# Softmax attention: the step's job ahead of both heads' transposes

## The chip, the cores and the metric

One core of one Trainium2 chip runs the whole program. The metric is the time on the device in microseconds (us), lower is better. Three runs of the kernel before took 1442.78, 1443.08 and 1447.5 us, so the median is 1443.08 us.

## The reference, cut to what matters

The program is a stack of six layers on a tensor x of 2 x 1024 tokens x 128 features: feed-forward, a decay attention, feed-forward, a mixture of experts, the softmax attention that this change touches, and a mixture of experts again. The touched layer is this one (B = 2, S = 1024, 16 heads of 64):

```python
qkv = jnp.einsum('bsm,qhdm->bqhsd', x, W_qkv)
qk = qkv[:, :2, :, :, :rope_dim]
qk_rot = qk * cos + _rotate_half(qk) * sin
qkv = qkv.at[:, :2, :, :, :rope_dim].set(qk_rot)
Q, K, V = (qkv[:, 0], qkv[:, 1], qkv[:, 2])
scores = jnp.einsum('bhqd,bhkd->bhqk', Q, K)
scores = jnp.where(causal, -jnp.inf, scores) / sqrt(DK)
attn = jax.nn.softmax(scores, axis=-1)
out = jnp.einsum('bhqk,bhkd->bhqd', attn, V)
out = out.transpose(0, 2, 1, 3).reshape(B, S, H * DK)
return jnp.einsum('bsh,dh->bsd', out, W_o)      # added to x
```

## The kernel before

`softmax_attention_phase` works on 8 pairs of heads (`PAIRS`). For a pair it runs 16 steps: batch 0 and then batch 1, and in each the 8 blocks of 128 query rows in the order 7, 0, 6, 1, 5, 2, 4, 3 (`ORDER`). Block i sees i + 1 blocks of keys. So steps alternate between large ones (i of 4 or more) and small ones. I call the 8 steps of one batch of one pair a half, and its steps s0 to s7: s0, s2, s4, s6 are large, s1, s3, s5, s7 small. There are 16 halves. The first pair and the last are written out, and the six between run in a loop with the same body.

The steps overlap. In a step that starts with scores of step n, TensorE (PE) issues, in this order:

- the scores of step n, both heads (L1129), and their causal mask (L1134);
- the output product of step n - 3, probabilities times v (L1166, `PV_LAG` 3);
- the transposes of step n - 2 of the first head (L1148, `turn(..., 0)`, `TURN_LAG` 2): one for each block of keys, so s0 to s7 turn 5, 4, 8, 1, 7, 2, 6 and 3 blocks a head;
- a job (`JOBS`): in s0 to s3 one of the four projections to q and k of the next half (L1107, three matmuls), in s4 and s5 half of the projection to v (L1112), in s6 and s7 half of the output projection of the previous half (L1175);
- the transposes of the same step of the second head (`turn(..., 1)`).

What runs off PE in a step:

- VectorE (DVE): the row maxima (L1298 for each head of a large step, L1303 for both of a small one), the reciprocals (L1307), its share of the copies of transposed blocks (L1212), the copy of the head's output (L1312), and in small steps the two pending jobs: `take_job(n - 1)` right after the maxima and the reciprocal, `take_job(n)` at the step's end. A job on DVE is either L1281 and L1282 (products with the rotation tables, and the swap of halves, which releases the buffer) or L1272 (adds the output projection to x).
- ScalarE (ACT): in a large step exp of the first head, the copy of the first quad, exp of the second head, the copy of the second head's first quad, then the scaling of step n - 1. In a small one both exps, then the copy, then the scaling. exp is L1236, a copy is L1217, the scaling L1228. It also takes the v jobs out (L1217).
- GpSimd (POOL): the scaling of the second head (L1074), and the second half of the rotation (L1064, L1067).

Two buffers set the order around the change. `turned` has two quads of up to four transposed blocks, even and odd. In a large step every head fills the even and then the odd one, so the second head's first transposes wait until ACT has copied the first head's even quad (`copied[0]`). In a small step the first head fills the even one and the second head the odd one. `projected` is a single buffer: a job on PE waits until the job of the step before has been taken out of it (`projection_copied`). Every engine runs its list in program order, and every wait is on a semaphore.

A half whose job list isn't full: in the first half s6 and s7 have no job, and in the last half s0 to s5 have none. In the first half s0 and s1 have no transposes.

Of the kernel before, what the change touches and what calls it, by code (L numbers as in the profile page):

```python
# [31 lines left out]
def token_tile(xT, t):  # L32

    per = T // P
    return xT[:, t // per, 1 + P * (t % per):1 + P * (t % per + 1)]
# [864 lines left out]
def softmax_attention_phase(nc, s, d, tag):  # L900
# [8 lines left out]
    TURN_LAG, PV_LAG = 2, 3  # L909
# [12 lines left out]
    with ExitStack() as ctx:  # L922
# [41 lines left out]
        def job_at(n):  # L964
            kind, number = JOBS[n % PHASE]
            return kind, number, n // PHASE

        def jobs_before(p, n):
            return p * N + (NJ - 2 + n) if not (isinstance(p, int) and p == 0 and n < PHASE) else NJ + n

        def half_of(p, n):
            return p * 2 + (n // PHASE + 1)

        def mixes(p, before, n):

            phase = n // PHASE
            return (p, 0) if phase == 1 else (before, 1)
# [8 lines left out]
        def iterations(p):  # L986
            return range(N if p is not None else PV_LAG + 1)

        def lagging(p, before, n, lag):
            if n >= lag:  # L990
                return (p, n - lag) if p is not None else (None, None)
            return (before, n - lag + N) if before is not None else (None, None)

        def has_job(p, n):
            kind, number, phase = job_at(n)
            if p is None:
                return False
            if isinstance(p, int) and p == 0 and kind == "mix" and phase == 0:
                return False
            return not (isinstance(p, int) and p == PAIRS - 1 and kind != "mix" and phase == 1)  # L1000

        def before_job(p, n):

            if isinstance(p, int) and p == PAIRS - 1 and n >= PHASE:
                return jobs_before(p, n) - NJ
            return jobs_before(p, n)
# [87 lines left out]
        def _(pe):  # L1094
            def project(half, b, kind, number, jobs, pair):
                if kind == "rope":
                    pe.wait_ge(w_split, pair + 1)
                else:
                    pe.wait_ge(v_loaded, pair * 16 + 16)
                if not (isinstance(jobs, int) and jobs == 0):  # L1100
                    pe.wait_ge(projection_copied, jobs)
                if kind == "rope":
                    kk, which = UNITS[number]
                    if isinstance(half, int) and half < 2:
                        pe.wait_ge(x_split, 2 * b + kk + 1)
                    for number, (w, x) in enumerate(((w_hi, x_hi), (w_hi, x_lo), (w_lo, x_hi))):
                        mm = pe.matmul(projected[:, :], w[:, which, :], x[:, 2 * b + kk, :], start=(number == 0),  # L1107
                                       stop=(number == 2))
                    mm.then_inc(proj_done, 1)
                else:  # L1110
                    for j in range(TPC):
                        mm = pe.matmul(projected[:, P * j:P * j + P], token_tile(s.xT, TB * b + TPC * number + j),  # L1112
                                       w_in[:, 2, :], start=True, stop=True)
                    mm.then_inc(v_done, 1)

            def scores(p, n):
                b, i = STEPS[n]
                if n % PHASE == 0:
                    pe.wait_ge(rope_done, p * (2 * NU) + (b * NU + NU))
                if large(n):  # L1120
                    pe.wait_ge(exp_done, p * (2 * N) + (2 * n + EXP0))
                else:
                    pe.wait_ge(exp_done, p * (2 * N) + (2 * n - 1 + EXP0))
                cols = P * (i + 1)
                for at in range(0, cols, 512):
                    upto = min(at + 512, cols)
                    for head in range(2):
                        base = score_at(n, head)
                        pe.matmul(score[:, base + at:base + upto], q[OWN[head], b, P * i:P * i + P], k[OWN[head], b, at:upto],  # L1129
                                  start=True, stop=(upto < cols), skip_group_check=True)  # L1130
                for part in range(2):
                    for head in range(2):
                        lo = score_at(n, head) + P * i + DK * part
                        mm = pe.matmul(score[:, lo:lo + P - DK * part], s.mask_l[OWN[head], part, :],  # L1134
                                       s.mask_r[OWN[head], part, DK * part:P], start=False, stop=(part == 1),
                                       skip_group_check=True)
                        if part == 1:
                            mm.then_inc(score_done, 1)

            def turn(p, n, of_head):  # L1140
                for z, head, lo, hi in QUADS[n]:
                    if head != of_head:
                        continue
                    if lo == 0:
                        pe.wait_ge(scaled[head], p * N + (n + 1))
                    pe.wait_ge(copied[z % 2], p * (NQ // 2) + (z // 2 + COPIED0))
                    for kb in range(lo, hi):
                        mm = pe.transpose(turned[:, z % 2, P * (kb - lo):P * (kb - lo) + P],  # L1148
                                          prob[:, n % NPROB, head, P * kb:P * kb + P], s.ident[:, :])
                    mm.then_inc(turned_done, 1)  # L1150

            def times_v(p, n):
                b, i = STEPS[n]
                if n % PHASE == 0:
                    if b:
                        pe.wait_ge(projection_copied, jobs_before(p, NJ - 1) + 1)
                    elif isinstance(p, int) and p == 0:
                        pe.wait_ge(projection_copied, NJ)
                    else:
                        pe.wait_ge(projection_copied, p * N + (NJ - 2 - N + PHASE + NJ))  # L1160
                pe.wait_ge(head_copied, p * N + (n + HEAD0))
                for z, head, lo, hi in QUADS[n][-2:]:
                    pe.wait_ge(copied[z % 2], p * (NQ // 2) + (z // 2 + 1 + COPIED0))
                for kb in range(i + 1):
                    for head in range(2):
                        mm = pe.matmul(out[OWN[head], :], v[:, TB * b + kb, OWN[head]],  # L1166
                                       probT[:, n % NTURNED, head, P * kb:P * kb + P], start=(kb == 0), stop=(kb == i))
                mm.then_inc(pv_done, 1)

            def mix(pair, b, g, jobs):  # L1170
                pe.wait_ge(w_out_loaded, pair * 16 + 16)
                pe.wait_ge(head_copied, pair * N + (PHASE * (b + 1) + HEAD0))
                pe.wait_ge(projection_copied, jobs)
                for j in range(TPC):
                    mm = pe.matmul(projected[:, P * j:P * j + P], headT[:, TB * b + TPC * g + j, :], w_out[:, :],  # L1175
                                   start=True, stop=True)
                mm.then_inc(mixed_done, 1)
# [6 lines left out]
            def steps(p, before):  # L1184
                for n in iterations(p):
                    if p is not None:
                        scores(p, n)
                    pair, m = lagging(p, before, n, PV_LAG)
                    if m is not None:
                        times_v(pair, m)  # L1190
                    turns, m_turn = lagging(p, before, n, TURN_LAG)
                    if m_turn is not None:
                        turn(turns, m_turn, 0)
                    if p is not None and has_job(p, n):
                        kind, number, phase = job_at(n)
                        if kind == "mix":
                            mix(*mixes(p, before, n), number, before_job(p, n))
                        else:
                            project(half_of(p, n), 1 - phase, kind, number, before_job(p, n), p + phase)
                    if m_turn is not None:  # L1200
                        turn(turns, m_turn, 1)
                if p is None:
                    for g in range(2):
                        mix(before, 1, g, LAST_JOBS + g)
# [770 lines left out]
```

## Time and profile before

The page of the profiled execution and the views of its trace give:

| | before |
|---|---|
| profiled execution | 1442.23 us |
| span in the trace | 1440.5 us |
| median of three runs | 1443.08 us |
| softmax attention, first scores to last output product | 584 to 1207 us |
| one half of it (from the second head's transposes of one s4 to those of the next) | 762.66 to 801.14 us |
| busy over the whole span | PE 1240.3 us (86%), DVE 1016.9 (71%), ACT 848.4 (59%), POOL 598.3 (42%) |

A row of the timeline has the start in us from the span's start, the duration in us, the engine, the line, the operation, what is written and read with its shape, and how many instructions are merged in the row; in brackets stands how long the engine sat idle before it and who ended that. Ends of matmuls are modelled and overlap the next start by a little, so lengths on PE are best read from start to start. A fp32 matmul other than a transpose shows as two instructions.

### The profile page before, as it was taken

To read this page: it belongs to the slowest core of one execution; us is meant where nothing else is said; L and a number is where in the kernel's file an instruction comes from. 1 tells how busy PE (TensorE), PEld (TensorE's weight loads), DVE (VectorE), ACT (ScalarE), POOL (GpSimd) and SP (SyncE) were. 2 spreads that over 40 slices of the span, in tenths; PEclk is the share of its full clock that TensorE was granted. 3 is DMA by queue.
4 is the path that set the end of the run, shared out by engine and by line. 5 is a ranking of instruction groups with operands and counts; after the bars stand their busy time and mean duration, and the time that the engine had idled before them with its cause. 6 is when DMAs were issued, how large, how long until landed. Compare 5 with 4: busy or idle time off the path is not lost. (4 is left out here: it accounts for less than half of the span.)

```text
span 1440.5 us, 28052 instructions
## 1 busy us (share of the span) xinstructions
PE 1240.3 (86%) x9088; PEld 908.8 (63%) x9088; DVE 1016.9 (71%) x2104; ACT 848.4 (59%) x1640; POOL 598.3 (42%) x593
## 2 busy tenths in 40 slices
PE   3776389787999995789999999999999986999998
PEld 2633345475677773566666666676666664677776
DVE  4745768667799996566666666666666655699997
ACT  2434235254777783465666666666666663687775
POOL 1224443143344431554445454555555523154441
PEclk9978679888999997899999999999999998999999
DMA  4000000000233320000000000000000000133322
GB/s 158 1 0 1 0 2 2 1 1 8 107 111 115 115 97 23 4 3 5 5 1 7 0 7 0 7 0 5 2 5 2 2 3 1 67 113 117 109 109 66
DMA packets 18487, 49.88 MB, mean 35 GB/s; under 512 B 2514, under 2 KB 9042, under 8 KB 14418
## 3 DMA queue, kind: packets, MB, share of 16 engines
q1 hardware_dynamic: 18420, 49.01, 9.8%
q8 instruction: 39, 0.64, 0.2%
q14 instruction: 28, 0.23, 0.1%
HBM read 47.67 MB, written 1.33 MB: 34 GB/s over the span
## 5 line engine op out<-in xcount | busy, mean ns | idle before, releaser
L1236 ACT ACTIVATE layer_prob<-layer_score,layer_neg_max 128x1024 f32<-128x1024 f32 (+7 forms) x256 | 189.0, 742 | 210.4 <-DVE layer_neg_max L1298 148.9
L1074 POOL TENSOR_TENSOR layer_prob<-layer_prob,layer_inverse 128x1024 f32<-128x1024 f32 (+7 forms) x128 | 146.9, 1148 | 299.7 <-DVE layer_inverse L1307 299.7
L1212 DVE COPY layer_probT<-layer_turned 128x384 f32<-128x384 f32 (+1 forms) x192 | 93.0, 484 | 172.6 <-PE layer_turned L1148 172.6
L1148 PE MATMUL layer_turned<-ident,layer_prob 128*128 128x128 f32 x1152 | 177.2, 282 | 35.3 <-ACT layer_probT L1217 32.3
L1675 ACT ACTIVATE layer_h<-layer_up,raw 128x512 f32<-128x512 f32 x272 | 184.3, 681 | 33.0 <-PE layer_up L1561 22.7
L1705 DVE TENSOR_TENSOR layer_gated<-layer_h,layer_gate 128x512 f32<-128x512 f32 x210 | 174.0, 839 | 14.2 <-DMA layer_gate<-layer_gate_rows 10.1
L1148 PEld LDWEIGHTS layer_turned<-ident,layer_prob 128*128 128x128 f32 x1152 | 125.7, 141 | 78.6 <-ACT layer_probT L1217 39.1
L1715 DVE TENSOR_TENSOR layer_h_lo<-layer_gated,layer_h_hi 128x512 fp32r<-128x512 f32 x210 | 171.1, 815 | 0.0
L1653 ACT ACTIVATE layer_h_hi<-layer_gated 128x512 fp32r<-128x512 f32 x210 | 131.8, 629 | 56.6 <-DVE layer_gated L1705 53.5
L1129 PE MATMUL layer_score<-layer_k,layer_q 64*128 64x512 f32 (+3 forms) x768 | 160.9, 524 | 2.5 <-ACT layer_prob L1236 2.4
L1166 PE MATMUL layer_out<-layer_probT,layer_v 128*64 128x128 f32 x2304 | 154.0, 278 | 9.6 <-ACT layer_probT L1217 5.2
L1298 DVE TENSOR_REDUCE layer_neg_max<-layer_score 128x1 f32<-128x1024 f32 (+3 forms) x128 | 124.6, 1015 | 32.6 <-PE layer_score L1134 32.6
L1166 PEld LDWEIGHTS layer_out<-layer_probT,layer_v 128*64 128x64 f32 x2304 | 123.7, 136 | 21.6 <-issue 6.5
L1559 PE MATMUL layer_up<-layer_n_hi,layer_w_hi 128*128 128x512 f32 x272 | 121.9, 448 | 2.3 <-DVE layer_n_lo L1792 1.0
L1501 POOL TENSOR_TENSOR layer_w_hi<-raw,layer_zeros 128x256 fp32r<-128x256 f32 x68 | 70.0, 1029 | 122.0 <-DMA raw<-in_experts 122.0
L1217 ACT ACTIVATE layer_probT<-layer_turned 128x512 f32<-128x512 f32 (+1 forms) x192 | 104.1, 542 | 22.5 <-PE layer_turned L1148 22.3
L1560 PE MATMUL layer_up<-layer_n_lo,layer_w_hi 128*128 128x512 f32 x272 | 107.8, 396 | 0.0
L1561 PE MATMUL layer_up<-layer_n_hi,layer_w_lo 128*128 128x512 f32 x272 | 107.7, 396 | 0.0
L1129 PEld LDWEIGHTS layer_score<-layer_k,layer_q 64*128 64x128 f32 x768 | 64.2, 188 | 57.8 <-issue 47.4
L1228 ACT ACTIVATE layer_prob<-layer_prob,layer_inverse 128x1024 f32<-128x1024 f32 (+7 forms) x128 | 99.5, 778 | 0.0
L1582 PE MATMUL layer_acc<-layer_h_hi,layer_w_hi 128*128 128x512 f32 x238 | 97.2, 408 | 1.9 <-DVE layer_h_lo L1715 1.4
L1584 PE MATMUL layer_acc<-layer_h_hi,layer_w_lo 128*128 128x512 f32 x238 | 93.3, 392 | 0.0
(240 smaller groups left out, 2453.8 us busy)
## 6 DMA issues: line engine op xcount, KB each, us to landing
layer_gate<-layer_gate_rows SPq DMA_DIRECT2D x30, 1024.0 KB, 4.6
raw<-in_experts SPq DMA_DIRECT2D x34, 257.0 KB, 2.7
rope<-in_rope SPq DMA_DIRECT2D x1, 2048.0 KB, 8.3
layer_w_in<-in_attn_in SPq DMA_DIRECT2D x8, 128.0 KB, 2.0
out<-x SPq DMA_DIRECT2D x1, 1024.0 KB, 5.1
layer_w_in<-in_attn_in SPq DMA_DIRECT2D x8, 64.0 KB, 1.7
layer_w_out<-in_attn_out SPq DMA_DIRECT2D x8, 64.0 KB, 1.7
maa_w<-in_maa_w SPq DMA_DIRECT2D x1, 320.0 KB, 7.9
```

The costliest lines, as they stand in the source:

```text
L1074: pool.tensor_tensor(row, row, inverse[:, n, 1:2].to_broadcast([P, P * (STEPS[n][1] + 1)]), ALU.mult).then_inc(scaled[1], 1)
L1129: pe.matmul(score[:, base + at:base + upto], q[OWN[head], b, P * i:P * i + P], k[OWN[head], b, at:upto], start=True, stop=(upto < cols), s ...
L1148: mm = pe.transpose(turned[:, z % 2, P * (kb - lo):P * (kb - lo) + P], prob[:, n % NPROB, head, P * kb:P * kb + P], s.ident[:, :])
L1166: mm = pe.matmul(out[OWN[head], :], v[:, TB * b + kb, OWN[head]], probT[:, n % NTURNED, head, P * kb:P * kb + P], start=(kb == 0), stop=(k ...
L1236: act.activation(prob[:, n % NPROB, head, 0:P * (i + 1)], score[:, at:at + P * (i + 1)], ACT.Exp, bias=neg_max[:, n, head:head + 1], accum ...
L1298: dve.tensor_reduce(neg_max[:, n, head:head + 1], score[:, at:at + cols], AX_X, ALU.max, negate=True)\
L1559: pe.matmul(slot, w_hi[:, parity, cols], n_hi[:, k, :], start=True, stop=False)
L1560: pe.matmul(slot, w_hi[:, parity, cols], n_lo[:, k, :], start=False, stop=False)
L1653: act.activation(h_hi[:, u, :], (h if shared(e) else gated)[:, u % RING, :], ACT.Copy).then_inc(hi_done, 1)
L1675: act.activation(h[:, u % RING, :], up[:, u % RING, :], ACT.Gelu, bias=raw[:, parity, u % 2:u % 2 + 1])\
L1705: dve.tensor_tensor(to, h[:, u % RING, :], gate[:, parity, 512 * (u // 2):512 * (u // 2) + 512], ALU.mult)\
L1715: dve.tensor_tensor(h_lo[:, u, :], (h if shared(e) else gated)[:, u % RING, :], h_hi[:, u, :].bitcast(F32), ALU.subtract).then_inc(lo_done, 1)
```

## The change

In a step of PE the job moves from between the transposes of the two heads to a place ahead of both. The order was scores, output product, transposes of the first head, job, transposes of the second head. It becomes scores, output product, job, transposes of the first head, transposes of the second head. No instruction is added or removed, and the lists of DVE, ACT, POOL and the DMA queues stay as they are.

```diff
                     if m is not None:
                         times_v(pair, m)
-                    turns, m_turn = lagging(p, before, n, TURN_LAG)
-                    if m_turn is not None:
-                        turn(turns, m_turn, 0)
                     if p is not None and has_job(p, n):
                         kind, number, phase = job_at(n)
                         if kind == "mix":
                             mix(*mixes(p, before, n), number, before_job(p, n))
                         else:
                             project(half_of(p, n), 1 - phase, kind, number, before_job(p, n), p + phase)
+                    turns, m_turn = lagging(p, before, n, TURN_LAG)
+                    if m_turn is not None:
+                        turn(turns, m_turn, 0)
                     if m_turn is not None:
                         turn(turns, m_turn, 1)
```

## Rows read from the trace of the kernel before

**Rows 1.** Busy us by engine (count) in two stretches: a full half, the last half.

```profile
777.00:815.50 38.50, 35.91 (x343) 26.50 (x342) 24.71 (x54) 24.15 (x55) 19.91 (x17) 1.00 0.01 2
1162.00:1198.00 36.00, 30.99 (x312) 22.45 (x310) 20.00 (x43) 23.28 (x53) 9.18 (x8) 1.00 0.01 3
```

**Rows 2.** Timeline of a large step, s0: maxima, exp, copy, second head's transposes.

```profile
779.11 2.36 DVE L1298 TENSOR_REDUCE layer_neg_max<-layer_score 128x1 f32<-128x1024 f32 x2 [0.65 <-PE layer_score L1134]
...
780.44 1.11 ACT L1236 ACTIVATE layer_prob<-layer_score,layer_neg_max 128x1024 f32<-128x1024 f32 x1 [2.91 <-DVE layer_neg_max L1298]
...
781.55 0.59 ACT L1217 ACTIVATE layer_probT<-layer_turned 128x512 f32<-128x512 f32 x1
...
782.19 0.77 PE L1148 MATMUL layer_turned<-ident,layer_prob 128*128 128x128 f32 x5 [0.92 <-ACT layer_probT L1217]
```

**Rows 3.** Timeline of the small step s7: DVE takes the job before; PE.

```profile
774.86 0.67 DVE L1272 TENSOR_TENSOR x<-layer_projected,x 128x512 f32<-128x512 f32 x1
774.91 0.55 PE L1148 MATMUL layer_turned<-ident,layer_prob 128*128 128x128 f32 x3
...
775.59 1.16 PE L1175 MATMUL layer_projected<-layer_w_out,layer_headT 128*128 128x128 f32 x8
...
776.58 0.49 PE L1148 MATMUL layer_turned<-ident,layer_prob 128*128 128x128 f32 x3
```

**Rows 4.** Timeline of the small step s1: DVE's end of the job before; PE; ACT.

```profile
784.61 0.75 DVE L1282 STREAM_SHUFFLE layer_by_sin<-layer_projected 128x512 f32<-128x512 f32 x1
...
785.01 0.66 PE L1148 MATMUL layer_turned<-ident,layer_prob 128*128 128x128 f32 x4
785.43 0.47 PE L1107 MATMUL layer_projected<-layer_x_hi,layer_w_hi 128*128 128x512 f32 x1
785.71 0.60 ACT L1217 ACTIVATE layer_probT<-layer_turned 128x512 f32<-128x512 f32 x1 [0.68 <-PE layer_turned L1148]
...
786.20 0.60 PE L1148 MATMUL layer_turned<-ident,layer_prob 128*128 128x128 f32 x4
```

**Rows 5.** Timeline of the small step s3: DVE's end of the job before; PE.

```profile
795.00 0.74 DVE L1282 STREAM_SHUFFLE layer_by_sin<-layer_projected 128x512 f32<-128x512 f32 x1
...
795.65 0.33 PE L1148 MATMUL layer_turned<-ident,layer_prob 128*128 128x128 f32 x1
```

**Rows 6.** Timeline of the small step s5: ACT takes out the job before; PE.

```profile
802.73 0.61 ACT L1217 ACTIVATE layer_v<-layer_projected 128x512 f32<-128x512 f32 x1
...
804.66 0.44 PE L1148 MATMUL layer_turned<-ident,layer_prob 128*128 128x128 f32 x2
```

**Rows 7.** Timeline of the large step s6: PE, first head, job, second head.

```profile
769.62 0.87 PE L1148 MATMUL layer_turned<-ident,layer_prob 128*128 128x128 f32 x6
...
770.33 1.06 PE L1175 MATMUL layer_projected<-layer_w_out,layer_headT 128*128 128x128 f32 x8
...
771.50 0.87 PE L1148 MATMUL layer_turned<-ident,layer_prob 128*128 128x128 f32 x6
```

**Rows 8.** Timeline after the last step's scores: the transposes of both heads, no job.

```profile
1199.41 0.77 PE L1148 MATMUL layer_turned<-ident,layer_prob 128*128 128x128 f32 x5
...
1200.85 0.74 PE L1148 MATMUL layer_turned<-ident,layer_prob 128*128 128x128 f32 x5 [0.67 <-ACT layer_probT L1217]
```

**Rows 9.** Timeline of the large step s2: transposes of the first and second head.

```profile
789.54 1.09 PE L1148 MATMUL layer_turned<-ident,layer_prob 128*128 128x128 f32 x8
...
791.78 1.10 PE L1148 MATMUL layer_turned<-ident,layer_prob 128*128 128x128 f32 x8 [0.45 <-ACT layer_probT L1217]
```

**Rows 10.** Timeline of the large step s4: DVE's end of the job before; PE.

```profile
797.93 0.73 DVE L1282 STREAM_SHUFFLE layer_by_sin<-layer_projected 128x512 f32<-128x512 f32 x1
...
798.75 0.99 PE L1148 MATMUL layer_turned<-ident,layer_prob 128*128 128x128 f32 x7
799.58 1.06 PE L1112 MATMUL layer_projected<-layer_w_in,xT 128*128 128x128 f32 x8
...
801.14 0.98 PE L1148 MATMUL layer_turned<-ident,layer_prob 128*128 128x128 f32 x7 [0.51 <-ACT layer_probT L1217]
```

## The prediction made before the run

> **What bounds the kernel now.** I read the busy shares by stretch first. In a full half of the softmax attention, 38.5 us long, PE is busy for 35.91 us and no other engine for more than 26.50 us [rows 1]. So PE's own list sets the pace there, and only what makes PE wait can be won or lost. The job is neither made shorter nor longer by the change. The question is what PE waits for in the old order and in the new one.
>
> Next I read the timeline, a large step and a small step apart, because the engines behind PE do different things in them.
>
> In a large step PE stands still in front of the second head's transposes: 0.92 us in s0, 0.45 in s2, 0.51 in s4 [rows 2, 9, 10]. The reader should follow s0 backwards. The transposes start at 782.19, ACT's copy of the first head's even quad at 781.55, ahead of it exp at 780.44, which waited for the row maximum that DVE began at 779.11, and DVE in turn had waited for PE's scores [rows 2]. So this start is pinned by a chain that begins with the step's scores. It is not pinned by the first head's transposes, which were over long before. That leaves slack behind the first head's transposes, and the new order spends it.
>
> In a small step there is no such chain, and the timeline shows no stall worth naming. But something comes very close: the job of the step before is taken out of `projected` by DVE only after this step's maxima, so the buffer comes free late. It is free at 784.61 + 0.75 = 785.36 in s1, where the job starts at 785.43 [rows 4]; at 795.00 + 0.74 = 795.74 in s3 [rows 5]; at 774.86 + 0.67 = 775.53 in s7, where the job starts at 775.59 [rows 3]. The first head's transposes have stood in front of the job and covered most of this wait: they start at 785.01, 795.65 and 774.91. Only in s5, where ACT takes the job out, is the buffer free early, at 803.34 against 804.66 [rows 6].
>
> **The change, part by part.** Everything on PE is relative to PE's own earlier work, since DVE's chain starts from scores. So I work out for each step how much later the second head's transposes, and with them the next scores, begin.
>
> *Small steps.* The job used to be ready to issue when the first head's transposes had been issued; now it is ready where they began. If the buffer is free at F and the transposes would begin at T and last D, the loss is the smaller of D and F - T: the wait is the same, but the work that filled it now comes after it. From the end of DVE's work to the start of the job PE needs 775.59 - 775.53 = 0.06 us [rows 3], which I add to F.
> - s1: F - T = 785.42 - 785.01 = 0.41; D = 785.43 - 785.01 = 0.42 [rows 4]. Loss 0.41. A job that waits is also longer in the timeline, 1.16 us for the waiting one of s7 [rows 3] and 1.06 for that of s6 [rows 7], because its first weights can't be loaded ahead. Here the wait is new, so this costs between 0 and 0.10; I take 0.05. Together 0.46.
> - s3: F - T = 795.80 - 795.65 = 0.15 [rows 5], with one block to turn. Loss 0.15.
> - s5: the buffer is free 1.3 us before [rows 6]. Loss 0.
> - s7: F - T = 775.59 - 774.91 = 0.68 [rows 3], so D decides. Its three blocks lie between the four of s1 (0.42, rows 4) and the one of s3 (not over 0.33, rows 5). I take D as 0.35. Loss 0.35.
>
> *Large steps.* The job comes first, and the first head's transposes start one job later: 0.77 us for a projection (786.20 - 785.43) [rows 4], and 0.89 us for the other two kinds (1.06 less the 0.17 by which the modelled end of such a job passes the next start, 775.59 + 1.16 - 776.58) [rows 3, 7, 10]. From the start of the first head's transposes to that of the second head's, ACT's copy of four blocks must fit. That lag is 1.44 us where nothing else stands on ACT [rows 8], and not under 0.70 + 0.64 = 1.34: from four transposes to the copy 785.71 - 785.01 [rows 4], from the copy to the next transposes 782.19 - 781.55 [rows 2].
> - s2: 789.54 + 0.77 + 1.34 to 1.44 is 791.65 to 791.75, the pinned start is 791.78 [rows 9]. Loss 0, by a hair.
> - s4: 798.75 + 0.89 + 1.34 to 1.44 is 800.98 to 801.08, pinned at 801.14 [rows 10]. The buffer is free at 797.93 + 0.73 = 798.66, before 798.75 [rows 10]. Loss 0, again by a hair.
> - s6: 769.62 + 0.89 + 1.34 to 1.44 is 771.85 to 771.95, against 771.50 now [rows 7]. Loss 0.35 to 0.45; I take 0.40. What is late next is ACT's own copy: it waits for the transposes, no longer for exp.
> - s0: pinned the latest of all, its stall of 0.92 us is longer than the whole job [rows 2]. Loss 0.
>
> *What else the job passes.* It issues no DMA. Its waits on weights (DMA and POOL) and on the heads' outputs are met long before: PE waits for the transposed blocks and for `projected` only in these rows. Behind a waiting job now stand both heads' transposes, on ACT and DVE the copies of them, and behind ACT's copy its scaling of the step before. The scaled rows are wanted a whole step later, so I cost that at nothing; if a small step's scaling came late it would cost what it is late. DVE is no earlier with anything: it takes a job only in the small step's places, in its own order. I find no stall that gets shorter. In the four small steps the transposes of both heads now run on directly; the switch between shapes may cost 0.05 us more or less a step, plus or minus 3 us over some 60 steps, and I count it as zero.
>
> *The sum.* s1 has both job and transposes in 14 halves (not in the first, nor the last), s3 and s6 and s7 in 15 each. 14 x 0.46 + 15 x 0.15 + 15 x 0.35 + 15 x 0.40 = 6.4 + 2.3 + 5.3 + 6.0 = 20 us. The profiled execution took 1442.23 us: 1440.5 of span and 1.7 around it. It becomes 1462.2, and with the 0.85 us by which the median lies above it, 1463 us.
>
> For the bounds: with the lag at 1.34, 0.41 in s1 and 0.28 in s7 the sum is 5.7 + 2.3 + 4.2 + 5.3 = 17.5; with 0.51 in s1, 0.42 in s7 and 0.45 in s6 it is 7.1 + 2.3 + 6.3 + 6.8 = 22.5. The switches make it 14.5 to 25.5, that is 1457.5 to 1468.5.
>
> **Rivals.**
>
> *The wait is given back (not slower).* PE stands still in each large step anyway, 0.45 to 0.92 us. If those starts were pinned by ACT and DVE running behind PE, a PE that comes 0.4 us later would simply wait 0.4 us less, and the time would stay at 1443 us. This decides as soon as DVE's row maximum starts when DVE is free and not when the scores are done. Against it: in s0 DVE sat idle 0.65 us until PE's scores were there [rows 2]. For it: in s2 and s4 DVE comes straight from a job, whose end at 798.66 in s4 comes only just before the output product ends at 798.75 [rows 10]. But that job follows the transposes of the small step before, and those are late as well. Chance 11%.
>
> *Faster.* That the job's early place saves more in changes of shape than it costs, 0.1 us in each of 60 small steps on top of the wait given back: 1437 us. No row shows such a saving. Chance 4%.
>
> *The hair breaks.* s2 and s4 have 0.03 to 0.16 us left. If the lag is 0.2 us longer there than in [rows 8], because exp of the second head or DVE's odd copy gets in the way, 30 steps lose some 0.1 to 0.2 us, 3 to 6 us more; and if every waiting job loses 0.10 us for its weights, s1 and s3 add 2. With the upper bound of the switches that is 1470 to 1476 us. Chance 13%.
>
> *The clock.* PE will be busy for a smaller share, some 36 of 39.8 us. Against a fall of the granted clock: in the last half, without jobs and with transposes of both heads directly behind each other, PE was busy for 31 of 36 us and the clock stayed at 1.00, the 2.4 GHz level [rows 1]. Should the transposes run at half that, 1152 of them at 0.83 / 7 = 0.12 us each [rows 10] would add some 135 us: 1580 us. The Trainium skill, "TensorE: Matmul & The Clock Gate", part on the PE-mode transpose, states that transposes don't count as activity in the way other matmuls do, which speaks against longer runs of them; by the last half's row this trace doesn't bear it out. Chance 2%.
>
> **How the numbers follow.** The forecast has 70%: 1463 us. 0.3% of this kernel is 4.3 us, about what a measurement tells from no change. Slower by more: 0.70 + 0.13 + 0.02, and a little of the first rival: 0.86. Within it: 0.09. Faster: 0.05. The range takes in the forecast with its bounds, half of the broken hair, and towards the first rival as much as a partial return would give (half of 20 us): 1451 to 1474.
>
> **What would show it right or wrong.** In the profile after, a wait of PE (weights of L1107 and L1175) for DVE L1282 and L1272 in s1, s3, s7, some 0.4, 0.15 and 0.7 us, and none in s5. In s6 the time from the end of the output product to the second head's transposes grows from 771.50 - 769.62 = 1.88 us to some 2.3, with ACT idle before its copy. s0, s2, s4 keep their distance from scores to second transposes. A half takes 1.3 to 1.4 us more than 38.48, evenly in all. It is wrong if DVE's maxima start later than the scores, if s5 stalls, or if the stalls of s0, s2, s4 fall by what the small steps gained.

## The result and the profile after

The changed kernel took 1465.02 us, the median of four runs (1462.33 to 1468.15), beside 1443.76 us for the kernel before. The ratio is 1.0139 with a 95% interval of 1.0115 to 1.0163, so the change made the kernel slower by 21 us. The forecast was 1463 us.

The profiled execution took 1462.33 us with a span of 1460.6, that is 20.1 us more span than before. The first scores of the softmax attention start at 583.52 us and the last ones at 1212.22, a distance of 628.7 us. Before it was 1192.93 - 584.33 = 608.6. The difference is 20.1 us as well: the whole loss lies in this phase.

The best view of it is the distance from the start of one step's scores (first row of L1129) to the next one's, read off PE's timeline and averaged over the 12 halves of the loop. This table is worked out from those rows; the experiments below are read in the same way.

```
us per step                  s0    s1    s2    s3    s4    s5    s6    s7    half
before                      5.89  3.85  6.05  3.99  5.29  4.09  4.63  4.70  38.49
after                       5.89  4.27  6.11  4.10  5.29  4.14  5.04  5.03  39.87
lost                        0     0.42  0.06  0.11  0     0.05  0.41  0.33   1.38
forecast, s0 to s7          0     0.46  0     0.15  0     0     0.40  0.35   1.36
```

The busy time by engine in a stretch of 40 us of full halves, and in the last half, whose s0 to s5 have no job, answers [rows 1] (start and end, length, then busy us and count of PE, PEld, DVE, ACT, POOL, the granted clock as a share of 2.4 GHz, DMA share and GB/s):

```profile
785.00:825.00 40.00, 36.39 (x342) 26.97 (x343) 25.20 (x55) 24.42 (x54) 19.21 (x16) 1.00 0.00 0
1182.00:1218.00 36.00, 29.70 (x308) 21.99 (x304) 19.29 (x42) 23.10 (x52) 9.17 (x8) 1.00 0.01 1
```

PE is busy for 91% of the first stretch. Before it was 93%. The clock was granted in full in both.

The waits between 600 and 1160 us of the changed kernel (who waited for whom, us in total, times, the longest):

```profile
PEld layer_projected L1107 <- DVE layer_by_sin L1282: 10.3, 24, 0.5
PEld layer_projected L1175 <- DVE x L1272: 10.2, 12, 0.9
PE layer_projected L1175 <- DVE x L1272: 8.0, 13, 0.7
PE layer_projected L1107 <- DVE layer_by_sin L1282: 4.8, 16, 0.4
```

PE's waits for DVE to free `projected` come to 8.0 + 4.8 = 12.8 us. In the kernel before, the same view of the same stretch has next to none of them on PE. Its weight queue (PEld) did wait there already, 12 times, all in s7:

```profile
PEld layer_projected L1175 <- DVE x L1272: 4.5, 12, 0.4
PE layer_projected L1175 <- DVE x L1272: 0.2, 1, 0.2
```

The small step s7 in the timeline after, which answers [rows 3]:

```profile
778.14 1.53 PE L1166 MATMUL layer_out<-layer_probT,layer_v 128*64 128x128 f32 x24
...
779.56 0.67 DVE L1272 TENSOR_TENSOR x<-layer_projected,x 128x512 f32<-128x512 f32 x1
...
780.28 1.16 PE L1175 MATMUL layer_projected<-layer_w_out,layer_headT 128*128 128x128 f32 x8 [0.61 <-DVE x L1272]
...
781.28 0.82 PE L1148 MATMUL layer_turned<-ident,layer_prob 128*128 128x128 f32 x6
```

DVE lets go at 780.23, the job starts 0.05 us later, PE has stood still for 0.61 us, and the transposes of both heads, six in a row, come after the job. Nothing of DVE's work is later against the scores than it was: it takes the job 2.56 us after the step's first scores in both kernels. What used to fill the wait has moved behind it.

The small step s1, which answers [rows 4]:

```profile
789.63 0.73 DVE L1282 STREAM_SHUFFLE layer_by_sin<-layer_projected 128x512 f32<-128x512 f32 x1
790.41 0.19 PEld L1107 LDWEIGHTS layer_projected<-layer_x_hi,layer_w_hi 128*128 128x128 f32 x1 [0.55 <-DVE layer_by_sin L1282]
790.41 0.50 PE L1107 MATMUL layer_projected<-layer_x_hi,layer_w_hi 128*128 128x512 f32 x1 [0.31 <-DVE layer_by_sin L1282]
...
791.23 1.04 PE L1148 MATMUL layer_turned<-ident,layer_prob 128*128 128x128 f32 x8
```

And the large step s6, which answers [rows 7]:

```profile
773.91 1.16 PE L1175 MATMUL layer_projected<-layer_w_out,layer_headT 128*128 128x128 f32 x8
...
774.90 0.82 PE L1148 MATMUL layer_turned<-ident,layer_prob 128*128 128x128 f32 x6
...
775.54 0.60 ACT L1217 ACTIVATE layer_probT<-layer_turned 128x512 f32<-128x512 f32 x1 [0.30 <-PE layer_turned L1148]
...
776.19 0.88 PE L1148 MATMUL layer_turned<-ident,layer_prob 128*128 128x128 f32 x6 [0.47 <-ACT layer_probT L1217]
```

Here the reader should look at ACT's bracket. ACT sat idle for 0.30 us until PE had turned the blocks. Before, ACT came to this copy straight from exp:

```profile
770.07 0.80 ACT L1236 ACTIVATE layer_prob<-layer_score,layer_neg_max 128x640 f32<-128x640 f32 x1 [1.47 <-DVE layer_neg_max L1298]
...
770.85 0.59 ACT L1217 ACTIVATE layer_probT<-layer_turned 128x512 f32<-128x512 f32 x1
```

From the job's start to the second head's transposes it is 776.19 - 773.91 = 2.28 us, and before it was 1.88 from the first head's transposes to the second's.

### The profile page after: what moved, and what is told of

The parts are those of the page before. It is cut to its first block and busy times, and to the rows that moved or that the text cites. A ratio compares the mean times of both kernels' runs of the same rounds, so it can differ in the third digit from the quotient of the medians.

```text
span 1460.6 us, 28052 instructions
## 1 busy us (share of the span) xinstructions
PE 1245.2 (85%) x9088; PEld 913.4 (63%) x9088; DVE 1021.6 (70%) x2104; ACT 852.0 (58%) x1640; POOL 595.4 (41%) x593
## 5 line engine op out<-in xcount | busy, mean ns | idle before, releaser
L1148 PE MATMUL layer_turned<-ident,layer_prob 128*128 128x128 f32 x1152 | 161.7, 276 | 38.1 <-ACT layer_probT L1217 36.8
L1148 PEld LDWEIGHTS layer_turned<-ident,layer_prob 128*128 128x128 f32 x1152 | 130.2, 141 | 63.5 <-ACT layer_probT L1217 37.4
L1129 PE MATMUL layer_score<-layer_k,layer_q 64*128 64x512 f32 (+3 forms) x768 | 161.0, 524 | 2.5 <-ACT layer_prob L1236 2.4
L1129 PEld LDWEIGHTS layer_score<-layer_k,layer_q 64*128 64x128 f32 x768 | 64.3, 188 | 55.9 <-issue 45.5
```

## Experiments

Two theories stood against each other, with a third beside them. By the theory of the waits PE loses where `projected` comes free late (s1, s3, s7) and where ACT's copy must wait for the transposes (s6). By the rival, the switch, PE itself pays for the new order in every step. By the last, the large steps give the wait back.

### The large steps alone, the small steps alone

In both, `turn(..., 0)` stands ahead of or behind the job according to the kind of step:

```diff
+            def job_first(n):
+                return large(n)        # the other kernel: not large(n)
...
+                    if m_turn is not None and not job_first(n):
+                        turn(turns, m_turn, 0)
                     if p is not None and has_job(p, n):
...
-                    if m_turn is not None:
+                    if m_turn is not None and job_first(n):
                         turn(turns, m_turn, 0)
```

> The job goes ahead of both heads' transposes in large steps (s0, s2, s4, s6) only; small steps keep the old order. Theory of the waits: only s6 loses, because there the job delays the transposes that ACT's copy then waits for, 0.40 us, and s2 0.05; s0 and s4 stay at 5.89 and 5.29 us. A half 38.49 + 0.45 = 38.95 us, the whole about 7 us above the kernel before. Rival, the switch: the order itself costs PE something in every step with a job, since weights of the job aren't loaded under the output product; the 20 us are then spread over all 8 steps, each large step loses 0.17 us and the whole is 10 us above.

> The job goes ahead of both heads' transposes in small steps (s1, s3, s5, s7) only. Theory of the waits: s1 loses 0.43, s3 0.10, s5 0.05, s7 0.33 us because projected is not yet free (s5: it is), large steps stay as before. A half 38.49 + 0.91 = 39.4 us, the whole about 13.5 us above the kernel before. Rival, the switch: each small step loses 0.17 us, s5 as much as s7, the whole is 10 us above. Rival, waits given back: the large steps after them get shorter by as much, the whole is within 3 us of before.

```
us per step                  s0    s1    s2    s3    s4    s5    s6    s7    half
large steps only            5.89  3.84  6.12  3.99  5.29  4.09  5.04  4.70  38.96
small steps only            5.88  4.27  6.05  4.10  5.29  4.13  4.64  5.03  39.40
```

The large steps alone: 1448.92 us, ratio 1.0047 (1.0030 to 1.0064), 5.8 us above before. The small steps alone: 1458.49 us, ratio 1.0111 (1.0089 to 1.0134), 15 us above. Each step loses what it lost in the full change, and the other kind of step isn't touched: 0.47 + 0.91 = 1.38 us a half. In s0 and s4 the new order costs nothing, in s7 0.33 us, so a fixed price of the order, the same in every step, is ruled out. The large steps don't take back what the small ones lose: s0, s2 and s4 behind late small steps are as long as before.

### A shorter job on DVE, in the new and in the old order

Both kernels leave out seven eighths of the product with the cosine table, so they compute something else and serve for the timing alone.

```diff
-                dve.tensor_tensor(by_cos[:, u % 2, :], projected[:, :], s.rope[:, 2 * kind, 512 * kk:512 * kk + 512], ALU.mult)
+                dve.tensor_tensor(by_cos[:, u % 2, 0:64], projected[:, 0:64], s.rope[:, 2 * kind, 512 * kk:512 * kk + 64], ALU.mult)
...
-                pool.tensor_tensor((q, k)[kind][:, b, at], by_cos[:, u % 2, :], by_sin[:, u % 2, :], ALU.add)\
+                pool.tensor_tensor((q, k)[kind][:, b, at], by_sin[:, u % 2, :], by_sin[:, u % 2, :], ALU.add)\
```

> New order, and DVE's product with the cosine table (L1281) done on 64 of 512 columns only, so that DVE lets go of projected some 0.5 us earlier in s1 and s3; GpSimd adds the sine part twice, so the rotation is not computed in full. To be read against the old order with the same cut. Theory of the waits: the loss of s1 and s3 falls from 0.43 and 0.10 us to the 0.05 to 0.10 us of the job's first weights, s6 and s7 lose 0.40 and 0.33 as ever; a half is 0.9 to 1.0 us longer than in the old order with the cut, against 1.38 without it. Rival, the switch: s1 and s3 lose what they lose without the cut, a half is 1.38 us longer.

> Old order with the same cut of DVE's product (64 of 512 columns, rotation not computed in full): the partner of the run before. Theory of the waits: s1 and s3 as in the kernel before (3.85 and 4.00 us), as nothing waited for the buffer there; s2 and s4 a little shorter (up to 0.3 and 0.1 us), as DVE comes to its maxima from a shorter job. A half 38.1 to 38.5 us.

```
us per step                  s0    s1    s2    s3    s4    s5    s6    s7    half
shorter job, new order      5.89  3.90  6.08  3.95  5.19  4.14  5.04  5.03  39.22
shorter job, old order      5.89  3.85  5.81  3.91  5.19  4.09  4.64  4.70  38.08
```

One run each: 1452.69 and 1440.28 us. With the shorter work on DVE the loss of s1 falls from 0.42 to 0.05 us and that of s3 from 0.11 to 0.04, while s6 and s7, whose jobs are not of this kind, lose 0.40 and 0.33 as ever. That shows the cause in s1 and s3: it is how long DVE holds the buffer.

Not expected was s2. It gained 0.24 us in the old order and nearly nothing in the new one, so the new order loses 0.27 there instead of 0.06. A half lost 1.14 us and not 0.9 to 1.0. The row maxima begin earlier behind a shorter job, so ACT's copy could be earlier. In the new order two things then hold up the second head in s2:

```profile
753.18 1.04 PE L1148 MATMUL layer_turned<-ident,layer_prob 128*128 128x128 f32 x8
...
753.81 0.60 ACT L1217 ACTIVATE layer_probT<-layer_turned 128x512 f32<-128x512 f32 x1
...
754.35 0.69 DVE L1212 COPY layer_probT<-layer_turned 128x512 f32<-128x512 f32 x1 [0.73 <-PE layer_turned L1148]
...
754.47 1.29 PE L1148 MATMUL layer_turned<-ident,layer_prob 128*128 128x128 f32 x8 [0.25 <-ACT layer_probT L1217]
...
755.09 0.42 PEld L1148 LDWEIGHTS layer_turned<-ident,layer_prob 128*128 128x128 f32 x4 [0.21 <-DVE layer_probT L1212]
```

ACT copies 0.63 us after the first head's transposes begin, so it is their start that sets the copy. And the second head's odd quad waits for DVE, whose copy of the first head's odd quad had itself waited 0.73 us for PE. The slack of s2 is nearly used up, and anything that speeds DVE up there turns the new order's transposes into the bound.

### DVE takes the job earlier

First in the new order and in all small steps: the taking of the previous job stands ahead of the row maxima.

```diff
                     done, last = lagging(p, before, n, 1)
+                    if p is not None and not large(n):
+                        take_job(p, before, n - 1)
                     if p is not None:
                         for heads in ((0,), (1,)) if large(n) else ((0, 1),):
                             row_max(p, n, heads)
                     if last is not None:
                         invert(done, last)
-                    if p is not None and not large(n):
-                        take_job(p, before, n - 1)
```

> New order, and in every small step DVE takes the job of the step before out of projected ahead of the row maxima instead of behind them and the reciprocals. Theory of the waits: the buffer is free before the output product ends in s1, s3 and s7, so those lose only 0.05 us each (s1 3.90, s7 4.75), but the maxima come 1.3 us later in s1 and s3 and with them exp, which the scores of s4 wait for: s3 to s4 get up to 0.4 us longer. A half 39.0 to 39.4 us, against 39.87 in the new order: still 8 to 14 us above the kernel before. Rival, the switch: the loss is in the order itself, so a half stays at 39.8 or goes above with the late maxima.

Then in s7 alone (`n % PHASE == PHASE - 1`), in the old and in the new order:

> Old order, and only in s7 DVE takes the job of s6 out ahead of the row maxima. In s7 the old order already waits for it (the job begins 0.33 us after the first head's transposes are issued), and DVE is idle 0.8 us before the maxima, longer than the 0.67 us of the taking. Theory of the waits: s7 goes from 4.70 to about 4.4 us, everything else stays, 15 halves gain 5 us: 1438 us. Rival, the switch: the small gap before this job is PE's own, and nothing changes (within 1 us).

> New order with the same early taking in s7 only. Theory of the waits: s7 goes from 5.03 to 4.4 or 4.45 us, the same as in the old order with it; s1, s3, s6 keep their losses. A half 39.25 us, 15 halves are 9 us below the new order. Rival, the switch: s7 stays 0.17 us or more above the old order's.

```
us per step                  s0    s1    s2    s3    s4    s5    s6    s7    half
new order, all small        5.89  3.90  6.11  3.96  5.29  4.13  5.04  4.35  38.67
old order, s7               5.89  3.85  6.05  3.99  5.29  4.09  4.63  4.30  38.09
new order, s7               5.89  4.28  6.11  4.10  5.29  4.14  5.04  4.35  39.19
```

The medians are 1442.65, 1438.19 and 1452.91 us; the ratios to the kernel before 1.0009 (0.9986 to 1.0032), 0.9953 (0.9935 to 0.9971) and 1.0051 (1.0032 to 1.0070). With the buffer free in time, s1, s3 and s7 of the new order are within 0.05 us of what they are in the old order with a buffer that is free in time (3.85, 3.91 and 4.30 us). So these three losses are the buffer's, but for 0.05 us each, which is taken up below. The total of the first kernel equals that of the kernel before for another reason as well: its 12 loop halves are 0.18 us longer each, but its first half, which is written out, takes 35.73 us and not 38.54. Runs of the kernel before lay between 1441.3 and 1448.7 us on that chip, which is why I read the steps and not the totals for anything under 5 us.

Two steps of the expectations missed, and with them the half, 38.67 us and not 39.0 to 39.4. I had s7 at 4.75 us in the first of these kernels, and it came to 4.35: I had set it against the old order's 4.70 and forgotten that the old order waits there as well. And I had expected the late maxima to hold up the scores of s4 by up to 0.4 us, but s3 took 3.96 us: they hold up nothing.

In the kernel before, DVE sat idle ahead of the maxima of s7:

```profile
773.65 1.23 DVE L1303 TENSOR_REDUCE layer_neg_max<-layer_score 128x2 f32<-128x1024 f32 x1 [0.82 <-PE layer_score L1134]
```

The timeline of s7 in the old order with the early taking shows what is gained:

```profile
771.03 0.42 DVE L1212 COPY layer_probT<-layer_turned 128x256 f32<-128x256 f32 x1 [1.13 <-PE layer_turned L1148]
771.37 0.68 DVE L1272 TENSOR_TENSOR x<-layer_projected,x 128x512 f32<-128x512 f32 x1
...
772.27 1.23 DVE L1303 TENSOR_REDUCE layer_neg_max<-layer_score 128x2 f32<-128x1024 f32 x1 [0.22 <-PE layer_score L1134]
...
773.52 0.55 PE L1148 MATMUL layer_turned<-ident,layer_prob 128*128 128x128 f32 x3
773.91 1.06 PE L1175 MATMUL layer_projected<-layer_w_out,layer_headT 128*128 128x128 f32 x8
```

DVE adds the job to x in time in which it only waited for scores; 0.22 us of the 0.82 are left. The job starts 0.39 us after the transposes, against 0.68 in [rows 3].

### ACT copies before it takes exp

What pins the second head's transposes in large steps? In the old order and then in the new one, ACT's copy of the even quad goes ahead of the first exp:

```diff
+                    if large(n):
+                        copy_quad(act, copy, turns, m_turn, evens[:1])
                     if p is not None:
                         exp(p, n, 0)
                         if not large(n):
                             exp(p, n, 1)
-                    if large(n):
-                        copy_quad(act, copy, turns, m_turn, evens[:1])
```

> Old order, and in large steps ACT copies the first head's even quad ahead of the first exp instead of behind it. This tests what pins the second head's transposes. If it is exp in front of the copy, PE no longer stands still before them in s0, s2, s4 (0.92, 0.45, 0.51 us): they follow the job directly, and ACT, which starts exp up to 0.6 us later in s0, passes a part of it on to the output product of the next small step. s0 5.89 to some 5.4 us, s1 longer by 0.5 to 0.8, s2, s4 shorter by 0.2 to 0.5; a half 37.9 to 38.6 us. If they were pinned by the first head's transposes, the stalls stay.

> New order with ACT's copy of the even quad ahead of the first exp in large steps, the partner of the same edit in the old order (a half 37.18 us there, 38.49 without it). Theory of the waits: in the new order the transposes come a job later (0.9 us), the copy after them and exp after the copy, so the edit holds exp up by 1.4 us and not by 0.6 in s0, and the output product of s1, s3, s5, s7 waits for the second head's copy. s0 5.6 to 5.8, s1 5.0 to 5.6, a half 39.5 to 41 us: the new order costs 2.3 us or more a half beside its partner, against 1.38 us without the edit. Rival, that the order costs a fixed amount wherever it stands: a half is 38.56 us.

```
us per step                  s0    s1    s2    s3    s4    s5    s6    s7    half
copy first, old order       5.29  4.54  5.52  4.07  4.66  4.09  4.31  4.70  37.18
copy first, new order       6.04  4.95  6.11  4.30  5.18  4.54  5.04  5.03  41.18
```

In the old order it took 1428.52 us, ratio 0.9882 (0.9859 to 0.9906); in the new one 1485.83 us, ratio 1.0274 (1.0242 to 1.0305). The first says that the pin was exp in front of the copy. The timeline of s0 and s1 in the old order with copy first:

```profile
738.77 0.76 PE L1148 MATMUL layer_turned<-ident,layer_prob 128*128 128x128 f32 x5
739.29 0.47 PE L1107 MATMUL layer_projected<-layer_x_hi,layer_w_hi 128*128 128x512 f32 x1
739.55 0.60 ACT L1217 ACTIVATE layer_probT<-layer_turned 128x512 f32<-128x512 f32 x1 [3.06 <-PE layer_turned L1148]
...
740.05 1.11 ACT L1236 ACTIVATE layer_prob<-layer_score,layer_neg_max 128x1024 f32<-128x1024 f32 x1
740.21 0.86 PE L1148 MATMUL layer_turned<-ident,layer_prob 128*128 128x128 f32 x5
...
741.30 0.49 PE L1129 MATMUL layer_score<-layer_k,layer_q 64*128 64x128 f32 x4 [0.23 <-ACT layer_prob L1236]
...
742.88 1.31 PE L1166 MATMUL layer_out<-layer_probT,layer_v 128*64 128x128 f32 x20 [1.00 <-ACT layer_probT L1217]
```

ACT had sat idle for 3.06 us before this copy. The stall of 0.92 us in front of the second head's transposes is gone, and in s1 a stall of 1.00 us in front of the output product has come, where 0.31 stood before: s0 gains 0.60 and s1 loses 0.69. The steps s2, s4 and s6 keep their gains (0.53, 0.63, 0.32), s3 loses 0.08. That is more than I had expected: 0.2 to 0.5 us in s2 and s4, nothing in s6, and a half of 37.9 us at least, where it is 37.18. In s6 I had seen no stall, but there was one: from the job to the second head's transposes the kernel before takes 771.50 - 770.33 = 1.17 us [rows 7], and such a job takes 0.89.

The second says how much the place of the job now matters. With this edit the new order is 4.00 us a half above the old one, without it 1.38. The edit gains 1.31 us a half in the old order and costs 1.31 in the new one: s1, s5, s3 and s0 lose 0.68, 0.40, 0.20 and 0.15, s4 gains 0.11. The same two steps there:

```profile
797.01 0.39 PE L1107 MATMUL layer_projected<-layer_x_hi,layer_w_lo 128*128 128x512 f32 x1
797.24 0.71 PE L1148 MATMUL layer_turned<-ident,layer_prob 128*128 128x128 f32 x5
797.88 0.60 ACT L1217 ACTIVATE layer_probT<-layer_turned 128x512 f32<-128x512 f32 x1 [3.27 <-PE layer_turned L1148]
...
798.37 1.11 ACT L1236 ACTIVATE layer_prob<-layer_score,layer_neg_max 128x1024 f32<-128x1024 f32 x1
...
798.53 0.77 PE L1148 MATMUL layer_turned<-ident,layer_prob 128*128 128x128 f32 x5 [0.58 <-ACT layer_probT L1217]
...
799.62 0.49 PE L1129 MATMUL layer_score<-layer_k,layer_q 64*128 64x128 f32 x4 [0.33 <-ACT layer_prob L1236]
...
801.20 1.31 PE L1166 MATMUL layer_out<-layer_probT,layer_v 128*64 128x128 f32 x20 [1.00 <-ACT layer_probT L1217]
```

Exp starts after the copy, the copy after the transposes, the transposes after the job. I had put s0 at 5.6 to 5.8 us, s1 at 5.0 to 5.6 and the half at 41 at most; they came to 6.04, 4.95 and 41.18. The direction and the place were right, and in s0 the chain costs more than I had worked out.

### The two edits that helped, together

> Old order with both edits that helped: the copy of the even quad ahead of exp in large steps, and DVE's early taking of the job in s7. They act in different steps, so their gains should add: a half 37.18 - 0.40 = 36.78 us, and some 21 us below the kernel before, 1422 us. Rival: in s7 ACT's later exp uses up what DVE's early taking gives, and it stays at 1428.

> As the run before, but in s0 ACT keeps the old order, exp before copy. With the copy first s0 gained 0.60 us and s1 lost 0.69, so leaving s0 alone should give s0 5.89 and s1 3.85, a half 36.69 us, 1 us in all below the run before, too little to tell by the total and plain in the steps.

```
us per step                  s0    s1    s2    s3    s4    s5    s6    s7    half
copy first, early s7        5.29  4.54  5.52  4.07  4.66  4.09  4.31  4.30  36.78
the same, s0 as before      5.88  3.86  5.52  4.07  4.65  4.09  4.31  4.30  36.68
```

The first took 1417.32 us (ratio 0.9827, 0.9799 to 0.9854), the second 1423.77 (0.9848, 0.9821 to 0.9874). In the loop the steps behave as expected, to 0.01 us, and the edits add. The totals can't tell the two apart, as their intervals overlap. I had expected the second to be 1 us in all below the first, and in the traces its phase is 1.1 us longer: 12 halves of the loop gain 1.2 us, but the first half and the last, which have fewer jobs and transposes, take 0.9 and 1.5 us more. The table of steps doesn't see these. Both beat both kernels of this study by more than their intervals.

## Why the prediction was right, and where it was off

**The path.** PE's own list bounds this phase, and every loss was to be read from what PE waits for. The two kernels with one kind of step each, and the sum of their losses, show it.

**Small steps.** The rule of the smaller of D and F - T held: 0.42, 0.11 and 0.33 us against 0.46, 0.15 and 0.35. Only s7 tests that it is the smaller one, as in s1 and s3 the two are all but equal. The shorter job and the early taking show that `projected` is the cause. s5 was given 0 and lost 0.05. One reading was wrong: "no stall worth naming" in the small steps of the old order. In s7 the job waited for the buffer there too, and freeing it early took 0.40 us off the old order's s7. The forecast didn't suffer from it, since that wait stands in both orders.

**Weights of a job that doesn't wait.** This step of the prediction was incomplete. It took the extra length of a job, 1.16 against 1.06 us, for a mark of jobs that wait. In the changed kernel the job of s6 doesn't wait and is 1.16 long all the same, and so is that of s5:

```profile
770.43 1.16 PE L1112 MATMUL layer_projected<-layer_w_in,xT 128*128 128x128 f32 x8
...
771.43 0.60 PE L1148 MATMUL layer_turned<-ident,layer_prob 128*128 128x128 f32 x4
```

From the job's start to the next transposes it is 1.00 us here and 0.99 in s6, where I had reckoned 0.89. Behind transposes the first weights of a job are loaded while PE still works, behind the output product they are not: in s2 of the changed kernel PE's weight queue idles 0.17 us in front of a job whose buffer is free.

```profile
795.01 0.19 PEld L1107 LDWEIGHTS layer_projected<-layer_x_hi,layer_w_hi 128*128 128x128 f32 x1 [0.17 <-issue]
```

But this gap is not new. In the old order it stands in front of the first head's transposes, which came next there. First s5 of the kernel before, then the waits of the weight queue for transposes between 600 and 1160 us, before and after:

```profile
804.66 0.20 PEld L1148 LDWEIGHTS layer_turned<-ident,layer_prob 128*128 128x128 f32 x2 [0.17 <-issue]
...
804.94 1.06 PE L1112 MATMUL layer_projected<-layer_w_in,xT 128*128 128x128 f32 x8
...
805.83 0.38 PE L1148 MATMUL layer_turned<-ident,layer_prob 128*128 128x128 f32 x2
```

```profile
PEld layer_turned L1148 <- issue: 28.1, 127, 1.3
PEld layer_turned L1148 <- issue: 6.1, 9, 1.2
```

What changes is who comes first behind the output product, and in s5 both kinds of work are longer there. The job takes 0.10 us more than before, and the transposes of both heads, now side by side, take 0.06 less (0.53 against 0.28 + 0.31). That leaves the 0.05 us of s5. The pair with the early taking in s7, where nothing waits either, gives the same two terms, and 0.05 us remain. In s1, with its three-matmul job, it is 0.03 more for the job and 0.02 more for the transposes. What the rows show is the idle weight queue and these lengths; why the load doesn't run ahead behind the output product no run here separates. The Trainium skill, "TensorE: Matmul & The Clock Gate", under "Step-by-step: what each phase is for", states that PE pulls weight loads ahead of matmuls in flight if their row groups don't conflict or a background buffer takes them; behind transposes this trace agrees, behind the output product it shows the load held back by 0.17 us, in both orders.

**Large steps.** s0 and s4 lost nothing, as worked out. s6 lost 0.41 against 0.40, but by two terms that were off in opposite directions: the job takes 0.99 us instead of 0.89, and the lag from the first head's transposes to the second's is 776.19 - 774.90 = 1.29 us instead of 1.34 to 1.44. The lower end had been put together from two rows, the upper one read from [rows 8]; here it is shorter than either, as ACT's copy starts 0.64 us behind the transposes and not 0.70. That the two errors cancel is luck; that the second head waits for the copy, and the copy for the transposes, is not.

s2 lost 0.06 us on average, and the average hides what happened: 0.12 in the halves of batch 0 and nothing in those of batch 1, from which the prediction's rows come. It isn't the path that the prediction priced either. The second head's transposes start no later against the scores than before; they last longer, because their odd quad needs DVE's copy of the first head's odd quad, and that copy now waits for PE. A half of batch 0 before, then after:

```profile
753.22 1.10 PE L1148 MATMUL layer_turned<-ident,layer_prob 128*128 128x128 f32 x8 [0.37 <-ACT layer_probT L1217]
```

```profile
757.06 0.69 DVE L1212 COPY layer_probT<-layer_turned 128x512 f32<-128x512 f32 x1 [0.49 <-PE layer_turned L1148]
...
757.25 1.21 PE L1148 MATMUL layer_turned<-ident,layer_prob 128*128 128x128 f32 x8 [0.32 <-ACT layer_probT L1217]
```

DVE's copy ends at 757.75, 0.50 us after the second head's transposes began, and a quad is turned in about 0.4 (0.42 from four transposes to the job, [rows 4]). In the next half, of batch 1, the same copy ends 0.34 us after that start, in time. The prediction had named DVE's odd copy only among the reasons for the broken hair.

**The sum.** 14 x 0.42 + 15 x (0.06 + 0.11 + 0.05 + 0.41 + 0.33) = 5.9 + 14.4 = 20.3 us against 20 forecast and 20.1 in the traces.

**The rivals.** The wait was not given back: DVE's maxima keep their distance from the scores (2.11 and 2.10 us in s0, 2.15 and 2.14 in s2), and s0, s2 and s4 didn't get shorter. Transposes side by side save 0.06 us in s5 and s7, but a longer job takes more than that, so no net saving appeared. The clock stayed at 1.00, at the 2.4 GHz level, in both stretches read, with up to 16 transposes in a row in PE's list. The broken hair came to 0.06 us in s2 and nothing in s4.

## What to carry to other kernels

Before moving work on an in-order engine, note for each piece when what it waits for is there, and by how much the piece in front of it covers that wait; the loss of a swap is the smaller of the wait and the cover, and here it could be read off one timeline row by row to within 0.05 us. A stall that is pinned from elsewhere is slack for such a move, but only until somebody removes the pin: the same order cost 1.38 us a half with the pin and 4.00 without it. And look at what the stalled engine's partner does in its idle time: ACT waited 3 us for the row maxima with a copy nearly ready to be made, DVE 0.8 us for scores with a buffer to be freed, and these two swaps gave 25 us.

## What the runs showed that I had not expected

That a job behind the output product is 0.10 us longer even where nothing makes it wait (1.16 against 1.06 us), and that the transposes that stood there before were longer too, by 0.06. That maxima 0.8 us later in small steps held up nobody: DVE starts them at 781.92, 1.56 us after the scores of that step instead of 0.72, and s3 takes 3.96 us and s4 5.29 all the same. And that ACT's plain swap of a copy and an exp is worth 1.31 us a half, nearly as much as the whole change had cost.
